# Moving indirect gathers out of one tile loop and spacing them in another, in a macaron block with a mixture of experts

**Profile.** How to read it: one execution, slowest core, us unless ns; L and a number is a source line. 1 busy time by engine, 2 the same in 40 slices (tenths; PEclk the granted TensorE clock), 3 DMA queues, 4 the chain that set the end, 5 groups by cost and what they waited for, 6 DMA issues and landing times. The chain is left out here.

```text
span 1225.3 us, 20307 instructions
## 1 busy us (share of the span) xinstructions
PE 1109.1 (91%) x6338; PEld 962.0 (79%) x6338; DVE 874.9 (71%) x1935; ACT 728.1 (59%) x1485; POOL 339.2 (28%) x402
## 2 busy tenths in 40 slices
PE   5568799899999999999999999999999999879856
PEld 5468777787878878888888888888888877669845
DVE  7764367778777787777877877778777777567326
ACT  4634445667666766776766767667677665335422
POOL 2722358400013553301243310133001043320242
PEclk9679899999999999999999999999999999979869
DMA  9858333100018914910373540001000022546433
GB/s 314 286 188 257 113 121 103 36 1 1 1 57 272 334 58 149 339 49 9 117 249 133 193 153 1 19 27 51 1 1 1 1 99 79 196 187 212 142 104 129
DMA packets 64503, 146.46 MB, mean 120 GB/s; under 512 B 7312, under 2 KB 48912, under 8 KB 63120
## 3 DMA queue, kind: packets, MB, share of 16 engines
q1 hardware_dynamic: 57808, 121.04, 29.5%
q0 software_dynamic: 6288, 18.88, 4.7%
q10 hardware_dynamic: 304, 5.24, 1.2%
HBM read 107.39 MB, written 78.91 MB: 152 GB/s over the span
## 5 line engine op out<-in xcount | busy, mean ns | idle before, releaser
L1528 PE MATMUL bank<-R 128*128 128x512 f32 (+2 forms) x1056 | 407.4, 386 | 36.6 <-DVE R L1198 9.5
L1530 PE MATMUL bank<-R 128*128 128x512 f32 (+2 forms) x1056 | 385.2, 365 | 0.5 <-issue 0.5
L1529 PE MATMUL bank<-R 128*128 128x512 f32 (+2 forms) x1056 | 384.5, 364 | 0.0
L1528 PEld LDWEIGHTS bank<-R 128*128 128x128 f32 x1056 | 209.4, 198 | 70.5 <-issue 27.8
L1530 PEld LDWEIGHTS bank<-R 128*128 128x128 f32 x1056 | 208.9, 198 | 29.5
L1529 PEld LDWEIGHTS bank<-R 128*128 128x128 f32 x1056 | 210.2, 199 | 23.1
L1350 DVE TENSOR_REDUCE soft<-bank 128x1 f32<-128x512 f32 x256 | 175.1, 690 | 71.6 <-PE bank L1530 67.2
L850 ACT ACTIVATE work<-bank,soft 128x512 f32<-128x512 f32 x256 | 175.4, 687 | 61.8 <-DVE soft L1350 61.6
L1343 DVE SCALAR_TENSOR_TENSOR R<-bank,bias,R 128x512 fp32r<-128x512 f32 x192 | 143.3, 748 | 67.9 <-ACT R L844 66.4
L861 ACT ACTIVATE R<-bank 128x512 fp32r<-128x512 f32 x256 | 139.3, 597 | 69.5 <-PE bank L1756 67.0
L1363 DVE TENSOR_TENSOR R<-bank,R 128x512 fp32r<-128x512 f32 x256 | 167.8, 679 | 6.7 <-ACT R L861 2.4
(11 more groups left out here) (158 smaller groups left out, 1586.6 us busy)
## 6 DMA issues: line engine op xcount, KB each, us to landing
xs_dram<-in_empty SPq DMA_DIRECT2D x16, 2176.0 KB, 12.4
work<-in_parts SPq DMA_DIRECT2D x64, 256.0 KB, 4.0
work<-in_ffn_w SPq DMA_DIRECT2D x34, 384.0 KB, 4.6
work<-xs_dram SPq DMA_DIRECT2D x96, 128.0 KB, 3.1
y_tiles<-work SPq DMA_DIRECT2D x48, 256.0 KB
w_dram<-work SPq DMA_DIRECT2D x16, 768.0 KB, 4.0
R<-w_dram SPq DMA_DIRECT2D x16, 768.0 KB
y_tiles<-in_empty ACTq DMA_DIRECT2D x2, 2176.0 KB
```

The lines of the kernel that those rows point to most:

```text
L1528: nc.tensor.matmul(out, ah, bh, start=(i == 0 and first), stop=False)
L1529: nc.tensor.matmul(out, ah, bl, start=False, stop=False)
L1530: last = nc.tensor.matmul(out, al, bh, start=False, stop=(i == n - 1))
```

**Old kernel.**

| | us |
|---|---|
| median of 3 runs | 1223.41 |
| the runs | 1221.42 to 1225.42 |
| the profiled execution | 1227.2 |
| its span | 1225.3 |
| PE busy | 1109.1 (91% of the span) |
| DVE busy | 874.9 (71%) |
| ACT busy | 728.1 (59%) |
| Pool busy | 339.2 (28%) |
| mean granted clock | 0.953 |

**Reference program.**

```python
probs = softmax(flat @ router_w.T)
topk_w, topk_idx = top_k(probs, 2); topk_w /= sum(topk_w)
shared = silu(flat @ shared_gate_w) * (flat @ shared_up_w) @ shared_down_w
xs = flat[tokens sorted by expert]
h = silu(ragged_dot(xs, gate_w)) * ragged_dot(xs, up_w)
routed = scatter_add(weight * ragged_dot(h, down_w))
ffn = shared + routed

x = x + 0.5 * ffn(layernorm(x))
x = x + attention(layernorm(x))     # 16 heads of 128, weights = codes * block scales
x = x + 0.5 * ffn(layernorm(x))     # the same weights as the first
```

**Modification.** In the first step no gather is issued until the last pair has been multiplied down (`r_dn` at 24). The four v weights are scaled ahead of that. Then Pool goes through batch 0 with a `halved` weight ahead of every second fetch, batch 1 with one whole weight ahead of each, batch 2 with one ahead of every second, batch 3 with one behind every second. Batch 0's combine leaves the loop on DVE and goes into the transition, ahead of its statistics; batch 1's goes ahead of unit 0's loop (k = 0) and into `between` of unit 0 (k = 1), with its statistics behind the last block in a lump; `COMBINE` gets one entry more.

In the second step a fetch waits for a count of evictions: batch 0 for one eviction more each time, batches 1 and 2 for one more every second fetch; batch 3 waits for one more of the shared expert's gate_up every second fetch. The places in SBUF where batches 2 and 3 of the first step land are shifted by one quarter of `xT`, and ACT's wait for a combine there moves with them. The wait for the gather's positions (`gpos`) goes into `stored`. ACT's and DVE's instructions in the transition are put in another order.

```diff
--- before.py
+++ after.py
@@ -78,6 +78,8 @@
 BLANKS = -(-(NR - 2 * FIRST_RUN) * P // REGION)
 
 COMBINE_AT = {21: (0, 1, 2), 22: (3, 4, 5), 23: (6, 7)}
+
+SLOW_FROM = 9
 
 
 O_XT = 0
@@ -311,7 +313,7 @@
 
 
 
-LANDING = {(0, 0): 0, (0, 2): 1, (0, 3): 2, (1, 0): 0, (1, 1): 1}
+LANDING = {(0, 0): 0, (0, 2): 2, (0, 3): 3, (1, 0): 0, (1, 1): 1}
 
 
 def landing(m, f, b, k, i):
@@ -350,7 +352,7 @@
 
 BEHIND = {56: ("L1", 0), 58: ("R1", 0), 60: ("L1", 1), 61: ("R1", 1)}
 
-COMBINE = {1: (2, 1), 2: (3, 0), 5: (3, 1)}
+COMBINE = {1: (2, 0), 2: (2, 1), 5: (3, 0), 6: (3, 1)}
 STATS = {0: ("a", 1), 4: ("a", 2), 8: ("a", 3), 53: ("1", 0), 57: ("1", 1)}
 
 STATS_END = {60: ("1", 2)}
@@ -518,16 +520,14 @@
                 out=m.xs_dram[f], out_offset=bass.IndirectOffsetOnAxis(ap=m.pos[:, k, n:n + 1], axis=0),
                 in_=rows_of(q)[:, i, :], in_offset=None).then_inc(s["scat0" if q < QB - 1 else "scat_3"], 16)
 
-    def gather(f, b):
-
-        pool.wait_ge(s["gpos"], 2 * TOPK * QB // 2 * f + TOPK * (b + 1))
-        for k in range(TOPK):
-            for i in range(QB):
-                n = QB * b + i
-                nc.gpsimd.indirect_dma_start(
-                    out=landing(m, f, b, k, i), out_offset=None, in_=m.y_tiles,
-                    in_offset=bass.IndirectOffsetOnAxis(ap=m.gpos[:, k, n:n + 1], axis=0))\
-                    .then_inc((m.y_first, m.y_in)[k][b], 16)
+    def fetch(f, b, j):
+
+        k, i = j // QB, j % QB
+        n = QB * b + i
+        nc.gpsimd.indirect_dma_start(
+            out=landing(m, f, b, k, i), out_offset=None, in_=m.y_tiles,
+            in_offset=bass.IndirectOffsetOnAxis(ap=m.gpos[:, k, n:n + 1], axis=0))\
+            .then_inc((m.y_first, m.y_in)[k][b], 16)
 
     def stored(f, b):
 
@@ -538,6 +538,7 @@
         for sem, n in zip(m.put, counts):
             pool.wait_ge(sem, n)
             pool.sem_inc(s["there"], 1)
+        pool.wait_ge(s["gpos"], TOPK * B * f + TOPK * (b + 1))
 
     pool.wait_ge(s["cst_in"], 32)
     for q in range(QB):
@@ -600,30 +601,35 @@
         pool.wait_ge(s["pre_mul"], 2 * e + 1)
         nc.gpsimd.tensor_tensor(lo, src, m.pre_w[:, 0, :], ALU.subtract).then_inc(s["pre_mul"], 1)
 
-
+    for kind, hh in values:
+        scaled(0, kind, hh)
+
+    pool.wait_ge(s["r_dn"], NPAIR)
     pool.wait_ge(s["blank"], 16 * BLANKS)
     stored(0, 0)
     pool.wait_ge(s["gu"], 2)
-    gather(0, 0)
-    for kind, hh in values:
-        scaled(0, kind, hh)
+    for j in range(TOPK * QB):
+        if j % 2 == 0:
+            halved(0, *values[j // 2])
+        fetch(0, 0, j)
 
     stored(0, 1)
     pool.wait_ge(s["r_xt"], MOST)
-    gather(0, 1)
-
-    pool.wait_ge(s["r_dn"], NPAIR)
-    for kind, hh in values:
-        halved(0, kind, hh)
-    weights(0, others[:5])
+    for j in range(TOPK * QB):
+        weights(0, others[j:j + 1])
+        fetch(0, 1, j)
     stored(0, 2)
-    pool.wait_ge(s["gu"], 4)
-    gather(0, 2)
-    weights(0, others[5:])
+    pool.wait_ge(s["gu"], 6)
+    for j in range(TOPK * QB):
+        if j % 2 == 0:
+            weights(0, others[8 + j // 2:9 + j // 2])
+        fetch(0, 2, j)
     stored(0, 3)
-    pool.wait_ge(s["gu"], 6)
-    gather(0, 3)
-    weights(1, values)
+    pool.wait_ge(s["gu"], 8)
+    for j in range(TOPK * QB):
+        fetch(0, 3, j)
+        if j % 2:
+            weights(1, values[j // 2:j // 2 + 1])
     for e in range(FIRST_PRE):
         presplit(e)
     weights(1, others)
@@ -685,18 +691,27 @@
 
     stored(1, 0)
     pool.wait_ge(s["gu"], 2 * QB + 2)
-    gather(1, 0)
+
+    for j in range(TOPK * QB):
+        pool.wait_ge(s["r_ev"], NPAIR + SLOW_FROM + j)
+        fetch(1, 0, j)
     stored(1, 1)
     pool.wait_ge(s["gu"], 2 * QB + 4)
-    gather(1, 1)
+    for j in range(TOPK * QB):
+        pool.wait_ge(s["r_ev"], NPAIR + SLOW_FROM + 8 + j // 2)
+        fetch(1, 1, j)
 
     stored(1, 2)
     pool.wait_ge(s["r_xt"], NPAIR + MOST)
-    gather(1, 2)
+    for j in range(TOPK * QB):
+        pool.wait_ge(s["r_ev"], NPAIR + SLOW_FROM + 12 + j // 2)
+        fetch(1, 2, j)
 
     stored(1, 3)
     pool.wait_ge(s["r_dn"], 2 * NPAIR)
-    gather(1, 3)
+    for j in range(TOPK * QB):
+        pool.wait_ge(s["gu"], 3 * QB + 1 + j // 2)
+        fetch(1, 3, j)
 
 
 
@@ -724,9 +739,9 @@
 
     def xt_hi(ph, q, kt, bk):
         act.wait_ge(s[f"xt{ph}"], KT * q + kt + 1)
-        if ph == "a" and q in (1, 2):
-
-            act.wait_ge(s["comb0"], q + 2)
+        if ph == "a" and q in (2, 3):
+
+            act.wait_ge(s["comb0"], q + 1)
         nc.scalar.activation(m.xT[:, 0, kt, q * S:(q + 1) * S], bank[bk][:], ACT.Copy).then_inc(s[f"xt_hi{ph}"], 1)
 
     rows_of = lambda q: m.rows[:, QB * q:QB * q + QB, :]
@@ -817,15 +832,11 @@
     tiles(0)
 
     xna = lambda b: m.xna[:, b % 2]
-    for k in range(2 * EARLY[0], 4):
+    for k in range(2 * EARLY[0], 6):
         shared(0, k)
         shared_hi(0, k)
-    shared(0, 4)
+    shared(0, 6)
     normalize("a", 0, xna(0), (2, 3))
-    shared_hi(0, 4)
-    shared(0, 5)
-    shared_hi(0, 5)
-    shared(0, 6)
     xt_his("a", 0, 2)
     shared_hi(0, 6)
     shared(0, 7)
@@ -1214,7 +1225,7 @@
                 dve.wait_ge(s["r_hhi"], NPAIR * f + p)
                 v_.tensor_tensor(m.hrT[:, b, 1, :], bank[4 + b][:, 0:2 * P], m.hrT[:, b, 0, :].bitcast(F32),
                                  ALU.subtract).then_inc(s["r_hlo"], 1)
-            for j in COMBINE_AT.get(p, ()):
+            for j in COMBINE_AT.get(p, ()) if f else ():
                 combine_block(f, 0, j // QB, j % QB)
 
     def combine_block(f, b, k, i):
@@ -1312,20 +1323,20 @@
 
     xna = lambda b: m.xna[:, b % 2]
     shared_h(0, 2)
-    combined(0)
-    statistics("a", 0)
     shared_h(0, 3)
-    root("a", 0)
     shared_mul(0, 4)
-    dve.wait_ge(s["rstda"], 1)
-    normalize("a", 0, xna(0), (0, 1))
+    combine_half(0, 0, 0)
     shared_lo(0, 4)
     shared_add(0, 1)
     shared_mul(0, 5)
-    combine_half(0, 1, 0)
+    combine_half(0, 0, 1)
     shared_lo(0, 5)
+    combined(0)
+    statistics("a", 0)
+    root("a", 0)
     shared_mul(0, 6)
-    combine_half(0, 1, 1)
+    dve.wait_ge(s["rstda"], 1)
+    normalize("a", 0, xna(0), (0, 1))
     xt_los("a", 0, 2)
     shared_lo(0, 6)
     shared_mul(0, 7)
@@ -1399,6 +1410,12 @@
 
     def between(u, point):
 
+        if u == 0:
+            combine_block(0, 1, 1, point)
+            if point == QB - 1:
+                for i in range(QB):
+                    block_taken(u, i)
+            return
         if u in COMBINE:
             combine_block(0, *COMBINE[u], point)
         if u in STATS:
@@ -1431,16 +1448,19 @@
     max_(0, 0)
     max_(0, 1)
     v_lo(0, 4)
+    combine_block(0, 1, 0, 0)
     rsum(0, 0)
     rsum(0, 1)
     v_lo(1, 5)
+    combine_block(0, 1, 0, 1)
     max_(0, 2)
     max_(0, 3)
     shared_add(0, 3)
     for qb in range(2, QB):
         rsum(0, qb)
         norm(0, qb)
-    combine_half(0, 2, 0)
+    combine_block(0, 1, 0, 2)
+    combine_block(0, 1, 0, 3)
     v_lo(2, 6)
     v_lo(3, 7)
 
```

**Forecast.** The prediction took the loops to be bound by PE, at 2.80 us a pair, with gathers causing gaps. Its terms, -16.0 + 12.4 + 1.85 - 6.7 - 11.1 = -19.6, gave 1207.6 profiled, 1203.8 as a median, range 1189 to 1219.

**After the run.** Change in run time: -1.5%.

| | us |
|---|---|
| median before | 1222.61 (4 runs, 1221.42 to 1225.42) |
| median after | 1204.25 (4 runs, 1203.41 to 1205.87) |
| ratio, with its 95% interval | 0.9848 (0.9827 to 0.9869) |
| forecast | 1203.8 (1189 to 1219) |
| span of the profiled execution, before and after | 1225.3, 1203.9 |

A forecast was written before the change was run, and what follows sets the result against it.

The forecast's parts named there:

- First loop, -16.0: First tile loop: its 16 gathers and batch 0's combine leave, so it runs at PE's 2.80 us a pair, gaining 16.0.
- Transition, +12.4: Between first loop and attention: batch 0's later gathers delay the transposes and PE then runs at half clock, costing 12.4 us.
- The term of the chain: Transition: batch 0's gathers, combine, statistics and root make the transposes start 9.4 us later.
- the clock's: Transition: after PE's stand of about 12 us, half clock for the next 6 us, another 3.0 us lost.
- Attention, +1.85: Attention's first units: batch 1's statistics in a lump on DVE cost 1.85 us, bounds -2.25 to +4.1.
- Second loop, batch 0, -6.7: Second tile loop: eight gathers, one per pair evicted, cost 1.5 us instead of the train's 8.2, gaining 6.7.
- Second loop, batches 1 and 2, -11.1: Second tile loop: sixteen gathers, two a pair, cost 8 us instead of 19.1, gaining 11.1.
- Tail, 0: After the second loop: batch 3's gathers, two behind each shared gate_up, land with 3.7 us of cover; 0 (+-1.5).
- each gather its price: Slower rival, everywhere: even a lone gather holds PE's signals for its own 1.1 us; +7.4, median 1230.8, chance 0.10.
- The holds aren't the gathers' doing: Slower rival, tile loops: something coinciding with gathers makes PE late, no loop gains; +14.3, median 1237.7, chance 0.05.
- Pairs hold like a train: Rival, second loop: two gathers a pair cost what sixteen in a row cost; -8.5, median 1214.9, chance 0.25.
- All holds vanish: Rival, whole kernel: any gate is enough and the transition costs its lower bound; -36.2, median 1187.2, chance 0.14.

The follow-up runs named there:

- e6: Kernel before, with the second step's 24 gathers of batches 0 to 2 as same-size direct DMAs from Pool (adds wrong rows): 1197.1 us in one run.
- e11: Changed kernel, with the second step's batches 2 and 3 fetched by same-size direct DMAs from Pool (adds wrong rows): 1202.7 us in one run.
- e3: Changed kernel, with the first step's batch 0 fetched inside the loop, one gather per eviction, and combined there: 1196.7 us, ratio 0.9757 to the kernel before.
- e5: Changed kernel, with all eight of batch 0's first-step gathers ahead of the four halved values: 1202.5 us, ratio 0.9817 to the kernel before.

**Why the prediction was right, and where it was not.**

*First loop, -16.0: right.* 18.3 were measured; over the stretch that was reckoned, 113.86 to the last gate, no gap but the last (2.38) is off 2.80. The rest is the start of the loop, which differs from run to run by 2.5.

*Transition, +12.4: right in kind, its terms off both ways.* +14.2 were measured. The rows of after, first POOL's: the first halved value and the last gather of batch 0.

```profile
149.08 0.40 POOL L586 CAST R<-work 128x256 fp32r<-128x256 f32 x1 [32.89 <-DMA y_tiles<-work]
...
163.18 0.94 POOL L527 DMA_INDIRECT R<-y_tiles,gpos  x1 [0.31 <-issue]
```

Then DVE's chain: the combine's two halves, the shared subtraction, statistics, root.

```profile
158.39 1.67 DVE L1239 SCALAR_TENSOR_TENSOR X<-R,wt,X 128x256 f32<-128x256 f32 x4 [2.81 <-DMA R<-y_tiles,gpos]
...
165.99 2.74 DVE L1239 SCALAR_TENSOR_TENSOR X<-R,wt,X 128x256 f32<-128x256 f32 x4 [3.53 <-DMA R<-y_tiles,gpos]
...
168.66 1.21 DVE L1194 TENSOR_TENSOR R<-work,R 128x512 fp32r<-128x512 f32 x1
...
169.78 1.39 DVE L978 BATCH_NORM_STATS2 stats<-X 128x6 f32<-128x256 f32 x4
...
171.62 0.55 DVE L1014 TENSOR_SCALAR ln<-mv 128x4 f32<-128x4 f32 x1
...
175.77 0.16 DVE L1021 SCALAR_TENSOR_TENSOR rstd<-mv,rstd 128x4 f32<-128x4 f32 x1
```

And PE's transposes behind it:

```profile
177.75 1.94 PE L1559 MATMUL bank<-cst,work 128*128 128x128 f32 x8 [14.57 <-DVE work L1027]
```

Against the last eviction (146.10), the first halved value starts 2.98 later, where `stored` was put at 1.70: it waits there for a store that has to land. The gather lands 2.8 us after its start, not 2.3; the combine's second half takes 2.74, not 1.67, and the subtraction 1.21, not 0.69; the eight gathers with their halved values took 0.7 longer than reckoned. So the transposes come 13.8 later instead of 9.4. PE stands idle 14.57 us, 12 were reckoned, and 0.50, the 1.2 GHz level, is granted behind it as forecast, but for some 4 us of work and not for 6: up to 181 by the window above, and 1.00 from 182 on.

```profile
182.00:183.00 1.00, 1.00 (x11) 1.00 (x10) 0.00 (x0) 0.00 (x0) 0.98 (x2) 1.00 0.10 30
```

From the transposes to the first exponential it takes 15.1 us, against 14.7 before, so with the half clock this stretch grew by 0.4 and not by 3.0: the loss at half clock, some 2 us (an estimate, half of those 4), is mostly made up in the rest, in part by shorter stands of PE (0.7 us instead of 2.0). The term of the chain was 4.4 too small, the clock's 2.6 too large. The combine's first half, at 158.39, took 1.67, with two gathers of Pool beside it; the second, with Pool's work on a weight beside it, 2.74. The Trainium skill, page "SBUF — State Buffer", section "Who interferes with whom", says that a DVE instruction with two inputs in SBUF contends with a GpSimd instruction that reads SBUF; the two halves fit that, no run here isolates it.

*Attention, +1.85: not seen.* +0.1. With a scatter of 902.5 to 908.8 between the kernels, a lump of 1.85 could not be told.

*Second loop, batch 0, -6.7: right.* Beside three in a row the gaps are 3.45, 2.50 and 2.95, together 0.5 over three of 2.80, where 1.5 were taken; then they are 2.80 beside a gather each.

*Second loop, batches 1 and 2, -11.1: wrong.* The step that failed is that batch 2's gathers were left in the loop. Batch 1's, in fours, cost 13.45 for the last four steps, where these take 10.78 without gathers (three of 2.80 and 2.38): 2.7; and from the last gate to the last eviction it takes 4.47, against 3.45 in e6: 1.0. So of the 19.1 some 3.7 were left in the loop, not 8. Batch 2's first gather was issued at 1166.84. The edit's own count asks for 21 evictions ahead of it (the 21st ended at 1165.27) and for the 24th, the loop's last (ended at 1170.21), ahead of the last two: at 1.25 us each no more than half of batch 2 could begin inside the loop, and three did.

*Tail, 0: wrong.* +6.4. For batch 3 the cover was worked out from gathers that start behind the last gate; that batch 2's gathers would run there first was not seen, though at two a pair sixteen gathers need eight pairs, and batch 1's begin when 17 of the 24 are done. The tail is 24.9 without them (e11). Second loop and tail together were forecast at -17.8 and measured at -17.5; that is why the sum came out. Of the signs set down beforehand, the loops kept theirs, with no "remote" idle of 5 us (3.32 at most) and 1.00 granted; the 5.95 came in the tail, where none was looked for.

The rivals: "each gather its price" falls by e3 (31.99 of 32.00 beside eight lone gathers). "The holds aren't the gathers' doing" falls by e6, in which all the gaps but the last are 2.80 when as many rows go without an index. The Trainium skill's sentence that DMA never contends with a compute engine (the same page and section as above) agrees with e6's direct DMAs; the indexed trains, with a gate 6.5 us behind its product, are a case in which a compute engine's work came late beside a DMA all the same. "Pairs hold like a train" falls by the fours, 2.7 and 2.55 for two of them against 8.2 for eight in a row, though the price moved to the tail in part. "All holds vanish" is what gathers 1.7 or 2 us apart do, for the loops; for the kernel it isn't, as Pool then ends last.

What stays open: why an indexed train makes PE's signals late beside the tiles and in the tail, but not in the transition (e5), not with batch 3's eight in the tail before, and by 2.25 us only beside attention. Length is part of it (four, eight, ten and sixteen cost 1.3, 8, 6 and 19), but these two trains of eight cost next to nothing. A train of Pool's indexed DMAs from a different source was not tried.

**What to carry to other kernels.**

Issue indexed DMAs from GpSimd one at a time beside a tight loop, with other Pool work between them (1.7 us from one to the next was enough here), and pace them by an event that can't have run ahead; a count that is already reached paces nothing. When a queue of transfers is slowed down, follow its last one: what no longer fits beside the loop runs behind it, where less hides it. Go through a forecast by stretches and not by its sum, since this one was right to 0.5 us with two terms wrong by six.

**What the runs showed of the hardware.**

A direct DMA of 128 rows of 1 KB takes Pool about 0.54 us to issue (eight in 4.25 to 4.36), the gather by index 0.95 with 0.3 to the next. Eight indexed ones in a row beside the tiles cost the loop 7 to 9 us in the kernel before, eight at 1.7 us or 2 us apart less than 1; eight in a row in the transition (e5) and in the tail before cost next to nothing. A gather's rows can be used 2.8 us after its start (163.18 to 165.99). After 14.57 us without work PE was granted 0.50 for its first 4 us, then 1.00.
